# A plan for GpSimd's indirect transfers: 12 scatters unpaced instead of 32, the rest spread over the scan's steps

## The edit

Twelve scatters instead of 32 are issued ahead of the scan. The other 52 follow a table: 2, 1, 2, 1, 2 in every five of the steps 0 to 19, one in each of the steps 20 to 24, and one in every second step from 26 to 54. Within a step the returning rows are now sent ahead of the scatters, after a wait for the step's product.

```diff
-        SCATTER_LEAD = 32
+        SCATTER_LEAD = 12
+        SCATTERS_AT = {t: (2, 1, 2, 1, 2)[t % 5] for t in range(20)}
+        SCATTERS_AT.update({t: 1 for t in range(20, 25)})
+        SCATTERS_AT.update({t: 1 for t in range(25, 55) if t % 2 == 0})
+        assert SCATTER_LEAD + sum(SCATTERS_AT.values()) == 4 * Q
...
                 for i in range(SCATTER_LEAD):
                     scatter(i)
+                sent = SCATTER_LEAD
                 for t in range(STEPS):
                     r, k, turn = round_of(t)
-                    if SCATTER_LEAD + t < 4 * Q:
-                        pool.wait_ge(sem("product"), turn)
-                        scatter(SCATTER_LEAD + t)
                     j = SLOT_AT.get(t - 1)
                     if j is not None and 3 <= j:
+                        pool.wait_ge(sem("product"), turn)
                         rows_back(j - 3)
+                    for _ in range(SCATTERS_AT.get(t, 0)):
+                        pool.wait_ge(sem("product"), turn)
+                        scatter(sent)
+                        sent += 1
```

## The program it belongs to

```python
xn = layernorm(x)                                  # x: (8, 512, 128)
# recurrent branch: conv, gates, then a scan over 512 tokens, state of 64
def step(state, bc):
    b_t, c_t = bc
    s = layernorm(state @ A_bar + b_t)
    return (s, c_t * s)
s = (scan(step) @ D_w.T + D_b) * sigmoid(gate)
# expert branch
topw, topi = top_k(xn2 @ moe_gate_w + moe_gate_b, 2)
h  = gelu(einsum('bsd,edh->ebsh', xn2, ew1) + eb1)
eo = einsum('ebsh,ehd->ebsd', h, ew2) + eb2        # weighted by softmax(topw)
...
out = x + s * silu(ffn)
```

## Baseline

| | us |
|---|---|
| median of 3 runs (lowest, highest) | 476.07 (473.67, 477.45) |
| the profiled execution's own time | 475.18 |
| its span | 473.3 |
| PE busy | 343.2 (73%) |
| DVE busy | 294.6 (62%) |
| ACT busy | 174.0 (37%) |
| POOL busy | 177.0 (37%) |

### One profiled run, no edit

The page is one execution under the profiler, slowest core; times in us unless marked ns, Lnnn a source line. Parts: engine busy times, 40 slices in busy tenths (PEclk is TensorE's granted clock), DMA queues, the critical chain, the costliest instruction groups (busy, mean ns, idle before and its releaser), DMA issues.

```text
span 473.3 us, 11495 instructions
## 1 busy us (share of the span) xinstructions
PE 343.2 (73%) x3964; PEld 254.1 (54%) x3980; DVE 294.6 (62%) x1348; ACT 174.0 (37%) x501; POOL 177.0 (37%) x240
## 2 busy tenths in 40 slices
PE   2869988690039988678898879778787768776760
PEld 1769856670025555557676668656565543433440
DVE  4785469950026766456574555568776666999970
ACT  1227835000002333335453555556675533131110
POOL 6050001277734445554443444343343431132111
PEclk9978959566558997879897998999999999888765
DMA  8299900042120112434554555694554415001001
GB/s 272 42 210 181 137 0 3 12 151 75 50 80 28 43 35 70 164 119 166 179 189 147 185 183 173 201 329 151 167 178 154 149 32 186 24 24 46 24 22 48
DMA packets 44156, 54.78 MB, mean 116 GB/s; under 512 B 6840, under 2 KB 28767, under 8 KB 44095
## 3 DMA queue, kind: packets, MB, share of 16 engines
q1 hardware_dynamic: 38975, 42.52, 31.0%
q0 software_dynamic: 4544, 9.39, 6.1%
q10 hardware_dynamic: 576, 2.10, 1.2%
HBM read 14.15 MB, written 16.63 MB: 65 GB/s over the span
## 4 chain that ended last, share of the span: by engine, by line
PE 44%; DVE 27%; issue 11%; another core or an unknown queue 9%; ACT 3%; DMA 2%; POOL 0%; SPq 0%; DVEq 0%; POOLq 0%; ACTq 0%
PE bank L1086 13%; PE bank L1444 8%; PE bank L1454 6%; DVE wT L987 3%; DVE sqj L973 2%; DVE xpad L1255 2%; PE bank L1414 2%; DVE ring L999 2%; PE bank L459 2%; PE bank L1437 2%; PE bank L1459 1%; PE bank L1350 1%; PE bank L445 1%; PE bank L1407 1%
## 5 line engine op out<-in xcount | busy, mean ns | idle before, releaser
L1086 PE MATMUL bank<-Mrep,wT 32*32 32x64 f32 x2368 | 68.8, 234 | 82.1 <-DVE wT L987 66.9
L1636 POOL DMA_INDIRECT token_rows<-rows_out,token_rows_i x78 | 75.6, 970 | 109.7 <-ACT rows_out L1557 81.9
L1086 PEld LDWEIGHTS bank<-Mrep,wT 32*32 32x32 f32 x2368 | 45.3, 112 | 126.9 <-issue 125.3
L1622 POOL DMA_INDIRECT sorted_rows<-late,slots x64 | 62.7, 980 | 56.0 <-PE bank L1086 26.6
L999 DVE SCALAR_TENSOR_TENSOR ring<-bank,Rho,Dv 128x64 f32<-128x64 f32 x112 | 31.7, 283 | 73.8 <-PE bank L1086 48.1
L1550 ACT ACTIVATE desk<-bank,record 128x128 f32<-128x128 f32 x156 | 48.8, 364 | 73.8 <-PE bank L1444 54.9
L1444 PE MATMUL bank<-desk,record 128*128 128x128 f32 x312 | 60.1, 319 | 0.0
L1454 PE MATMUL bank<-record,desk 128*128 128x129 f32 x312 | 51.2, 289 | 0.0
L1444 PEld LDWEIGHTS bank<-desk,record 128*128 128x128 f32 x312 | 44.3, 205 | 8.1 <-issue 2.1
L1454 PEld LDWEIGHTS bank<-record,desk 128*128 128x128 f32 x312 | 44.4, 205 | 0.1
L1542 ACT ACTIVATE desk<-bank,cols 128x128 f32<-128x128 f32 x78 | 35.9, 460 | 3.0 <-PE bank L1437 3.0
(11 more groups left out here) (320 smaller groups left out, 630.4 us busy)
## 6 DMA issues: line engine op xcount, KB each, us to landing
record<-experts SPq DMA_DIRECT2D x78, 290.5 KB
sorted_rows<-zero_rows SPq DMA_DIRECT2D x2, 2515.5 KB, 27.6
desk<-sorted_rows SPq DMA_DIRECT2D x26, 193.5 KB
pulls<-token_rows SPq DMA_DIRECT2D x8, 516.0 KB, 4.9
X<-in_L_attn_x ACTq DMA_DIRECT2D x4, 512.0 KB, 6.3
out<-xT SPq DMA_DIRECT2D x8, 256.0 KB, 2.1
token_rows<-rows_out,token_rows_i POOLq DMA_INDIRECT x78
experts<-in_L_ffn_ew SPq DMA_DIRECT2D x1, 1024.0 KB, 6.5
```

The source lines that it names most:

```text
L1086: t = pe.matmul(psY[q], wT[q, 32 * c:32 * c + 32], Mrep[q, c, :], start=(c == 0), stop=(c == 1))
L1622: pool.indirect_dma_start(sorted_rows[h], bass.IndirectOffsetOnAxis(ap=slots[:, j, q:q + 1], axis=0), sort_rows[:, q, :], None)\
L1636: pool.indirect_dma_start(token_rows[h], bass.IndirectOffsetOnAxis(ap=token_rows_i[:, g:g + 1], axis=0), rows_out[:, g % OUT_PLACES, :], N ...
```

## Timing with the edit

Run time went down by 5.6%.

The changed kernel took 453.06 us (median of 4 runs, 446.62 to 456.49) against 476.61 us (median of 4 runs, 473.67 to 477.45) before: a ratio of 0.944, with a 95% interval of 0.932 to 0.957. Ratios here go by the executions within 1.5% of the fastest of their kernel, two of the changed kernel's four, and so differ a little from the quotients of the medians. The profiled execution of the first measurement was the slowest of its four, at 456.49 us with a span of 454.7 us; the repeat's profile (span 449.5 us) shows the same stages and is given beside it, with no profile of the kernel before from its chip.

A forecast was written before the change was run, and what follows sets the result against it. The prediction took the kernel to be bound, where the change acts, by a stall at the first scan step: 476 minus 25 us, side effects zero net, gives 451; it predicted 450 us, range 441 to 463.

The forecast's parts named there:

- main term: At the first scan step, the unpaced run ends 25.2 us earlier and the release follows with the same lag: minus 25 us.
- A stall that ends with the run of scatters: At the first scan step, TensorE's signal gets through only once GpSimd's scatters are over; VectorE idles 32.08 us.
- Side effects of zero net: Across the scan, GpSimd's near saturation in the first 20 steps and later softening: zero net, several us either way.
- short stalls in the first 20 steps: With 1.6 scatters a step, 2.0 us of issue per 2.05 us step, such waits may appear; no separate size.
- a softer stretch behind them: After the first 20 steps, one scatter per two steps, lasting to step 54, should soften the stalls; no separate size.
- The strongest rival: In the scan, saturated GpSimd running ahead brings five stops of 5 to 6 us, about 478 us; slower given 0.05.

The follow-up runs named there:

- the repeat: The changed kernel measured once more, unaltered, beside the last of the experiments: 448.72 us against 466.57 us for the kernel before, 0.962.

## Afterwards

### Why the prediction held in its main term and missed one step

**The main cause.** GpSimd's unpaced scatters, sent 0.30 us behind one another, kept the engines that wait for TensorE from going on at the scan's first step. Before, VectorE stood idle for 32.1 us there, until 137.21 us; with 12 unpaced scatters instead of 32 it stood for 4.1 us, until 109.68. Cutting the unpaced run to 12 and nothing else moved that update to 108.97 us and the kernel from 470.4 to 457.4 us on one chip; putting the 32 back into the changed kernel moved it back to 136.85 us and left 466.7 us.

**A stall that ends with the run of scatters: right, with a limit.** The prediction read the 32 us as a signal that gets through only once GpSimd's run of scatters is over. Four kernels with 12 unpaced scatters started the first update at 108.97 to 109.73 us and two with 32 at 136.85 and 137.21. With all 32 left in and a clearing of about 1 us between them from the twelfth on, the update started at 111.39 us, with 39 us of scatters still to come: it is scatters sent closely one after another that hold things up, and neither the completed half nor a busy GpSimd. The word "only" went too far: in a later run of close scatters in that kernel a wait of 7.9 us ended in the middle of it.

**The main term of minus 25 us: right, a little small.** It took the run to end 25.2 us earlier and the lag behind its last scatter to stay the same. Measured, that lag was 5.0 us after 32 scatters and 2.3 us after 12, so the first update came 27.5 us earlier.

**Side effects of zero net: the step that failed.** The prediction expected short stalls in the first 20 steps, a softer stretch behind them, and zero in all. The first 20 steps, with 1.6 scatters a step, took 51.8 instead of 41.7 us, and VectorE's waits for the step's product grew there from 8.6 to 18.2 us. With one scatter a step they took 40.2 us after the same early start, and within the changed kernel the steps with two scatters took 2.90 us and those with one 1.93, so the pairs cost it. The relief expected of one scatter per two steps afterwards did not show as a gain either: the second round took 74.6 us against 73.0 before. It showed only as a loss avoided: with one scatter in each of those steps, beside the returning rows, the round took 92.1 to 92.3 us, because a scatter and a returning row then went out in 22 steps, which took 3.1 us each, where a step with one transfer took 2.1. The sum by stages of the two profiles is minus 27.5 us for the start, plus 10.1 for the first 20 steps, plus 1.6, plus 0.5 and minus 4.1 for the next three rounds, and plus 0.8 to the end. So the side effects came to about plus 9 us in these profiles and not to zero, and the whole to the minus 18.6 us of their spans (473.3 to 454.7). The profiled execution of the changed kernel was the slowest of its four; by the medians the gain is 23.6 us, and the 450 us forecast stood against 453.06 us. That it came so near is partly luck: a main term 2.5 us larger than forecast and 4.1 us from the fourth round, which nothing in the forecast names, made up for most of the loss in the first 20 steps. Those 4.1 us go with the new order, by which returning rows wait for the step's product: in that round GpSimd's only transfers are returning rows, and it sent two of them between two updates twice there, where the kernel before did so seven times.

**The strongest rival, that the saturated GpSimd stops the scan again and again: it happened in small.** It was priced at five stops of 5 to 6 us, which would have given everything back; what came was 9.6 us more of waiting in the first 20 steps, in pieces of up to 1.6 us.

**What is not shown** is where the hold-up sits. TensorE's rows put the product's end at 106.1 us in the kernel before, 31 us ahead of VectorE's start. The Trainium skill, Perfetto Trace Analysis, section "Summary: the profiler window per engine type", says that a matmul's end is an estimate and that the spread of the signal is hidden. In these traces a late product and a late signal look alike. The Trainium skill, Perfetto Trace Analysis, section "DMA Instruction — SWDGE (GPSIMD)", says that the row of a DMA issued by GpSimd ends when the descriptors are written, not when the data have moved. The trace agrees: in the kernel before, the last unpaced scatter's row ended at 132.18 us, and the load that waits for all of that half's scatters was issued 1.34 us later, in this timeline row:

```profile
133.52 1.45 SPq L1685 DMA_DIRECT2D desk<-sorted_rows  x3
```

So SyncE had seen all 32 scatters complete by 133.52 us, and VectorE, which waits for TensorE, started only 3.69 us later: the hold-up outlasts the scatters' data. Nor is it shown whether the 0.30 us between scatters or the rate at which they are sent is what counts, since the pauses changed both.

A lock between VectorE and GpSimd alone does not explain the stall: ScalarE was held to the same moment (137.33 us before, 109.80 after), and a memset on GpSimd did not hold the update. The Trainium skill, SBUF — State Buffer, section "SBUF: two separate sides", describes such a lock as one between these two engines alone; no run here shows one.

### What to carry to other kernels

When several engines resume at the same moment after a wait that no event explains, look at what another engine stopped doing just before; here it was a run of GpSimd's indirect transfers, and one experiment with pauses inside the run showed that neither their number as such nor GpSimd's being busy holds the others up. Transfers moved out of such a stall are not free elsewhere: a step of the scan took about 1 us longer when two of them went out in it instead of one (2.9 to 3.3 against 1.8 to 2.2 us), so count, for each step, all of GpSimd's transfers, not only the kind that is being moved. Price the stretch that receives the work by its own rows before calling the move neutral.

### What the runs showed of the hardware

- VectorE's release after a close run of indirect transfers came 0.7 us after the end of the last row for a pair, 2.1 to 2.3 us after twelve, 3.6 us after a run of 21 in the kernel with pauses and 4.9 to 5.0 us after 32: over these lengths the lag grows with the run.
- In the changed kernel VectorE's update inside a round (L999) waited 11 times until no event that the profile shows. All 11 waits ended 0.68 to 0.98 us after the end of a GpSimd transfer's row.
- SyncE's load went out 1.34 us after the last of 32 close scatters, which it waits for, while VectorE, ScalarE and GpSimd, waiting for TensorE, went on 5.0 to 5.3 us after it.
- A single pause of 1.25 us after twelve close scatters did not end VectorE's wait; it ended in the third such pause, 0.58 us after a scatter's row had ended.
- Within a close run of 26 us some waits ended on the way (after 2.6 and 7.9 us) and one lasted 14.1 us.
